# TensorE's expert tiles 24 to 47 as a loop of three rounds of eight tiles

### What is the reference?

```python
x = x + gnn(layernorm(x), src, dst, W_in, b_in, W_out, b_out)   # six diffusion steps over 103125 edges
xn = (layernorm(x) normalised again) * gamma + beta             # 3125 x 256
top_vals, top_idx = top_k(xn @ Wr + br, 2)
w = softmax(top_vals)
for e in range(8):
    h = gelu(xn @ W1[e] + b1[e])                                # 256 -> 512
    y = y + (h @ W2[e] + b2[e]) * w_full[..., e, None]          # 512 -> 256
x = x + y
```

### Which lines change?

TensorE's tiles 24 to 47 become the body of a loop of three rounds, each of eight tiles, with the tiles before and after it still written out. In the loop the values of the semaphore waits are the loop's register times 8 (or 16) plus a constant, and the index into the table is 8 times that register plus a constant. Each round reads the expert of its first tile and of the tile three before it at its start, and those of the next two past tiles within its first two tiles. The written-out part behind the loop begins with four reads, for tiles 45 to 48. The matmuls, their order and their waits are the same; no other engine's instructions are changed.

```diff
--- before.py
+++ after.py
@@ -415,6 +415,7 @@
         WG_AT, POS_AT, CNT_AT = 16, 64, 300
         TURN_AT = (T - 10, T - 5)
         F_CONST = 16 * 7
+        LOOPED = (24, 48)
 
         def turn_slot(w):
 
@@ -457,7 +458,7 @@
 
             def load(j, eng):
                 _, values = nc.values_load_multi_w_load_instructions(
-                    table[0:1, j:j + 1], engines=[eng.engine], min_val=0, max_val=most,
+                    table[0:1, bass.ds(j, 1)], engines=[eng.engine], min_val=0, max_val=most,
                     skip_runtime_bounds_check_because="a minimum with it made the table")
                 return values[0]
             return load
@@ -2067,9 +2068,13 @@
                 if m == T - 3:
                     positions(7, POS_AT, planes_a, oh_pos_a, (0, GA), True, True, 0).then_inc(S["tok_ps"], 1)
 
-            def transposed(j):
+            def on(n, i, each=1):
+
+                return n if i is None else each * i + n
+
+            def transposed(j, i=None):
                 u = j % FU
-                pe.wait_ge(g_in[u], 16 * (j // FU + 1))
+                pe.wait_ge(g_in[u], on(16 * (j // FU + 1), i, 16))
                 if j in (1, 2):
                     pe.wait_ge(S["psum_read"], LAST + T + 3 + j)
                 if 2 < j < 2 + LAG:
@@ -2148,7 +2153,7 @@
                         for low in range(2):
                             pe.lower_ap(w_block(past, 1, low, block * D, D))
 
-            def hidden(j, b, home):
+            def hidden(j, b, home, i=None):
                 u, r = j % FU, j % 2
                 if b == 0:
 
@@ -2157,7 +2162,7 @@
                     if j == 1:
                         pe.wait_ge(S["lg_ok"], T - 4)
 
-                    need(pe, S["gelu_ok"], j - 1)
+                    need(pe, S["gelu_ok"], on(j - 1, i, FU))
                 for n, (low, part) in enumerate(((0, 0), (0, 1), (1, 0))):
                     for k in range(DK):
                         at = k * H + b * 128
@@ -2167,31 +2172,57 @@
                 if b == HK - 1:
                     last.then_inc(S["ffn_h"], 1)
 
-            def result(j, b, part, alone):
+            def result(j, b, part, alone, i=None):
                 u, r = j % FU, j % 2
                 if b == 0:
-                    pe.wait_ge(S["hs_ok"], j + 1)
-                    need(pe, S["y_ok"], j - 1)
+                    pe.wait_ge(S["hs_ok"], on(j + 1, i, FU))
+                    need(pe, S["y_ok"], on(j - 1, i, FU))
                 if b == 0 and not alone:
-                    pe.wait_ge(S["xgT_ok"], j + LAG + 1)
+                    pe.wait_ge(S["xgT_ok"], on(j + LAG + 1, i, FU))
                 for n, (hp, low) in enumerate(((h_hi, 0), (h_hi, 1), (h_lo, 0))):
                     last = te.matmul(ps[:, 4 + r, 0:D], hp[u % FR][:, b, :],
                                      w_block(part, 1, low, b * D, D),
                                      start=(b == 0 and n == 0), stop=(b == HK - 1 and n == 2))
                 if b == HK - 1:
                     last.then_inc(S["ffn_y"], 1)
+
+            def eight_tiles(i):
+
+                def entry(n):
+                    return parts(FU * i + n, pe)
+                own, past = entry(LOOPED[0]), {n: entry(LOOPED[0] - LAG + n) for n in range(1)}
+                for n in range(FU):
+                    j = LOOPED[0] + n
+                    for b in range(HK):
+                        addresses(own, past[n], b)
+                        result(j - LAG, b, past[n], False, i)
+                        if b == 0:
+                            transposed(j + 2, i)
+                        hidden(j, b, own, i)
+                        if b == 0:
+                            if n + LAG < FU:
+                                past[n + LAG] = own
+                            if n + 1 < LAG:
+                                past[n + 1] = entry(j + 1 - LAG)
+                            if n + 1 < FU:
+                                own_next = entry(j + 1)
+                    own = own_next
             transposed_rows(T - 2)
             logits(T - 3)
             pe.wait_ge(S["tables_ok"], 1)
             pe.wait_ge(S["w_in"], 16 * 2 * NE)
-            ffn_tiles(pe, FT, FA, LAG, (parts,), HK, transposed, hidden, result, between, tables_ready, addresses)
-
-
-def ffn_tiles(eng, count, second, lag, tables, steps, transposed, hidden, result, between, tables_ready, addresses=None):
-
-
-    entries = {0: [load(0, eng) for load in tables]}
-    for j in range(count + lag):
+            ffn_tiles(pe, FT, FA, LAG, (parts,), HK, transposed, hidden, result, between, tables_ready, addresses, end=LOOPED[0])
+            with pe.Fori(0, (LOOPED[1] - LOOPED[0]) // FU) as i:
+                eight_tiles(i)
+            ffn_tiles(pe, FT, FA, LAG, (parts,), HK, transposed, hidden, result, between, tables_ready, addresses, first=LOOPED[1])
+
+
+def ffn_tiles(eng, count, second, lag, tables, steps, transposed, hidden, result, between, tables_ready, addresses=None, first=0, end=None):
+
+
+    end = count + lag if end is None else end
+    entries = {j: [load(j, eng) for load in tables] for j in range(max(0, first - lag), first + 1)}
+    for j in range(first, end):
         for b in range(steps):
             if addresses is not None:
                 addresses(*entries.get(j, (None,)), *entries.get(j - lag, (None,)), b)
@@ -2203,7 +2234,7 @@
                 hidden(j, b, *entries[j])
             if b == steps - 1 and j == 0:
                 transposed(2)
-            if b == 0 and j + 1 < count and j + 1 != second:
+            if b == 0 and j + 1 < min(count, end) and j + 1 != second:
                 entries[j + 1] = [load(j + 1, eng) for load in tables]
         entries.pop(j - lag, None)
         between(j)
```

### Where does the old version spend its time?

How to read it: one execution, slowest core, us unless ns; L and a number is a source line. 1 busy time by engine, 2 the same in 40 slices (tenths; PEclk the granted TensorE clock), 3 DMA queues, 4 the chain that set the end, 5 groups by cost and what they waited for, 6 DMA issues and landing times.

```text
span 1258.0 us, 26287 instructions
## 1 busy us (share of the span) xinstructions
PE 1169.9 (93%) x7856; PEld 824.2 (66%) x7856; DVE 701.9 (56%) x1425; ACT 418.4 (33%) x806; POOL 223.8 (18%) x278
## 2 busy tenths in 40 slices
PE   5798999999999999999999999998998988888884
PEld 3586766676666666666666666665665667878773
DVE  7888999993434334432454334432546667545466
ACT  1576666661000000000122021110222255656573
POOL 3000000000111111211000000000222255465552
PEclk8998999999999999999999999999999998999997
DMA  6111011014344333443343033311233322122456
GB/s 158 48 49 31 26 34 33 25 32 110 85 109 100 70 89 88 89 96 70 87 139 98 29 112 100 102 55 28 80 128 113 88 93 80 60 77 77 119 165 197
DMA packets 77196, 105.98 MB, mean 84 GB/s; under 512 B 13559, under 2 KB 62510, under 8 KB 76988
## 3 DMA queue, kind: packets, MB, share of 16 engines
q1 hardware_dynamic: 63997, 75.26, 19.9%
q0 software_dynamic: 11376, 25.55, 9.1%
q10 hardware_dynamic: 1740, 4.11, 1.3%
HBM read 77.00 MB, written 37.49 MB: 91 GB/s over the span
## 4 chain that ended last, share of the span: by engine, by line
PE 80%; DVE 9%; issue 4%; DMA 2%; ACT 2%; DVEq 1%; another core or an unknown queue 1%; ACTq 0%; POOL 0%; SPq 0%; POOLq 0%
PE ps L1997 43%; PE ps L2051 10%; PE ps L1975 7%; PE ps L2164 5%; PE ps L2178 5%; PE ps L1943 4%; DVE v_b L1236 4%; PE ps L1911 1%; DMA h_ring<-h_dram 1%; PE ps L2079 1%; ACT v_b L1081 1%; PE ps L1922 1%; DVE adj L1143 1%; PE ps L2107 1%
## 5 line engine op out<-in xcount | busy, mean ns | idle before, releaser
L1997 PE MATMUL ps<-v_a,adj 125*125 125x512 f16 x1375 | 297.3, 379 | 0.0
L1997 PE MATMUL ps<-v_b,adj 125*125 125x512 f16 x1250 | 270.2, 379 | 1.4 <-DVE v_b L1261 1.4
L1997 PEld LDWEIGHTS ps<-v_a,adj 125*125 (+1 forms) x1375 | 187.6, 136 | 109.0
L1997 PEld LDWEIGHTS ps<-v_b,adj 125*125 x1250 | 170.6, 136 | 100.8 <-issue 1.8
L956 ACT ACTIVATE t_hi<-ps,cinv 125x256 f32<-125x256 f32 x125 | 59.2, 474 | 458.2 <-PE ps L1997 401.8
L1243 DVE SCALAR_TENSOR_TENSOR t_hi<-ps,cinv,t_hi 125x256 f32<-125x256 f32 x125 | 60.3, 483 | 238.7 <-ACT t_hi L956 238.7
L1236 DVE TENSOR_TENSOR v_b<-v_b 125x2560 f16<-125x2560 f16 x125 | 180.3, 1487 | 6.3 <-PE ps L1943 5.6
L2051 PE MATMUL ps<-v_b,adj 125*125 125x512 f16 x625 | 143.5, 387 | 0.0
L931 ACT ACTIVATE adj<-ps 125x625 f32 (+1 forms) x125 | 112.2, 906 | 66.0 <-PE ps L1943 65.1
L2164 PE MATMUL ps<-v_b,adj 128*128 128x128 f16 x1344 | 116.8, 222 | 13.5 <-issue 12.5
L1975 PE MATMUL ps<-v_a,adj 125*125 125x512 f16 x500 | 122.8, 378 | 0.0
(11 more groups left out here) (279 smaller groups left out, 997.7 us busy)
## 6 DMA issues: line engine op xcount, KB each, us to landing
h_ring<-h_dram SPq DMA_DIRECT2D x125, 125.0 KB
v_a<-L_ffn_W SPq DMA_DIRECT2D x32, 256.0 KB, 3.3
v_b<-L_ffn_W SPq DMA_DIRECT2D x32, 256.0 KB, 3.3
adj<-w_dram SPq DMA_DIRECT2D x16, 512.0 KB
adj<-y_dram SPq DMA_DIRECT2D x8, 560.0 KB
w_dram<-w_hi SPq DMA_DIRECT2D x32, 128.0 KB, 1.9
hx_dram<-h_dram POOLq DMA_DIRECT2D x25, 125.0 KB, 2.4
hx_dram<-x POOLq DMA_DIRECT2D x25, 125.0 KB, 3.2
```

The lines of the kernel that those rows point to most:

```text
L1997: last = te.matmul(ps[0:NP, u, :], of_tile(adj[0:NP, 0:ADJ], i, u, a * NP, NP), source[:, a, :], start=(a == 0), stop=(a == T - 1))
```

### How fast was the old version?

| | before |
|---|---|
| median of three runs | 1258.68 us (1255.2 to 1259.18) |
| profiled execution | 1259.78 us, span 1258.0 us |
| TensorE busy | 1169.9 us, 93% of the span |
| expert tiles on TensorE | from about 1030 to 1241 us |
| mean granted TensorE clock | 0.975 |

### What did the forecast say?

TensorE was taken to bound the changed stretch. Register work at four places, 5 us, and computed waits, 4 us, less about 2 us falling into existing gaps, gave 7 us more: 1265.7 us, range 1257 to 1281 us.

### What happened to the run time?

The edit hardly moved the run time (+0.22%).

| | before | after |
|---|---|---|
| median of 42 runs each | 1257.69 us (1252.69 to 1261.37) | 1259.82 us (1255.64 to 1265.55) |
| ratio after : before | | 1.0022, 95% interval 1.0014 to 1.0030 |
| profiled execution: time, span | 1259.78 us, 1258.0 us | 1261.36 us, 1259.5 us |
| TensorE busy | 1169.9 us | 1175.0 us |
| mean granted TensorE clock, profiled execution | 0.975 | 0.973 |

The loop costs 0.22%, 2.1 us by the medians and 2.8 us by the ratio. One execution differs from the next by as much (the standard deviation of the changed kernel's runs is 2.2 us), so one pair of traces cannot carry so small a difference by its spans. It can show where idle time has moved.

A forecast was written before the change was run, and what follows sets the result against it.

The forecast's parts named there:

- The prediction's 7 us: Whole kernel: the added time forecast to reach the end, from register work at four places and computed waits.
- TensorE bounds the stretch and nearly all reaches the end: Changed stretch: TensorE, busy 27.0 and 27.5 of 30 us, sets the pace, so nearly all added time, 7 us, arrives.
- the computed waits I put at 0.15 us a tile, 24 tiles, 4 us: Looped tiles: some five computed wait values a tile cost 0.15 us a tile, 4 us over 24 tiles.
- 1.3 us at each of four places, 5 us: Three round heads and the loop's exit: jump, two reads and addresses do not quite hide, costing 1.3 us each, 5 us.
- about 2 us of this: Changed stretch: the part of the added register work that falls into gaps already there, about 2 us.
- The sequencer has little lead to spare: Changed stretch: TensorE's sequencer is barely ahead, as gaps such as 0.50 us at a tile's head show.
- The other side: Changed stretch: 7.9 us of "issue" are mostly late instructions, the repeated body comes sooner; half saved gives 1255 us.

The follow-up runs named there:

- the reads alone: Kernel before, all 56 tiles written out with constant waits and no jump, but with all table reads of the loop: 1257.38 us, ratio 0.9992 (0.9973 to 1.0011).
- shifted: Kernel before with 128 more instructions (256 repeated waits) at the start of TensorE's program: 1262.09 us, ratio 1.0039 (1.0020 to 1.0057).

### Why was the prediction right in direction and wrong in size?

**The main cause.** The kernel is slower by 0.22% because at the head of a round the jump, the table reads and the address registers keep TensorE's sequencer, which sends the matmuls, for longer than its lead over them: 2.15 us against 0.94 us at tile 40, a gap of 1.21 us. The gaps at tile heads from tile 24 to tile 48 rose from 1.35 to 3.73 us, 2.4 us, beside 2.1 to 2.8 us that the kernel lost. With the loop kept and the reads moved away from the heads these gaps were 0.22 us and the kernel took 1258.15 us, a ratio of 0.9996 (0.9980 to 1.0012) to the kernel before, where the loop as changed had 1.0022 (1.0014 to 1.0030). With thirty more sequencer instructions at the three heads, 9.5 us at the 0.106 us each, the loop took 1266.74 us, 11.0 us over its kernel before, some 8 us more than the loop's own cost. The prediction's 7 us was some three times the measured cost, and its likeliest outcome, slower by over 0.3% at 0.66, did not come; within 0.3%, at 0.24, did.

**"TensorE bounds the stretch and nearly all reaches the end"** came out in the sum for the thirty more instructions: 8 of 9.5 us arrived by the medians of four runs (some 6 and 8 us in the two runs at an unchanged mean clock of 0.974). The way there was not so plain: in the trace gaps within tiles fell by 5.3 us and the lower clock took 3.4 us more. For small pauses at every tile it was wrong: ten more sequencer instructions ahead of each of 24 tiles left 10.2 us of gaps at their heads, but the gaps within tiles fell by 7.2 us, and the kernel took 1258.87 us beside 1255.70 us, a ratio of 1.0028 (1.0008 to 1.0049).

**The step that failed: "the computed waits I put at 0.15 us a tile, 24 tiles, 4 us".** They cost nothing that could be measured. The trace has 42 such instructions in 24 tiles, most of 32 ns, and not five a tile. They run while matmuls are queued, but for two of them in the gap ahead of tile 40, some 0.2 us: the loop with all its computed waits and jumps, but no read at its heads, kept the time of before to 0.9996 (0.9980 to 1.0012). Without this term the prediction's own sum is 5 - 2 = 3 us, and 2.1 to 2.8 us was measured.

**"1.3 us at each of four places, 5 us"** was right in kind and too large, and the size was partly luck, as the gap of 0.50 us that it tripled was none of this kind. The gaps ahead of tiles 24, 32, 40 and 48 were 0.45, 0, 1.21 and 1.55 us, 3.2 us. Tile 48 had 0.92 us of that before, as TensorE's sequencer waited there for VectorE until 1209.40 us, so the change added 2.3 us. With the 0.9 us by which gaps within tiles fell, 1.8 us went into gaps that were there: "about 2 us of this" was sized well. Two reads and the addresses alone fit: written out without the jump they left no gap ahead of tile 40, and that kernel took 1257.38 us, a ratio of 0.9992 (0.9973 to 1.0011). Ahead of tile 32 even the jump was hidden: the granted clock was 0.57 from 1149 to 1153 us, and the sequencer had come 2.5 to 2.7 us ahead of the matmuls. Whether that head shows a gap where the clock falls elsewhere, no run tells.

**"The sequencer has little lead to spare"**, read from a gap of 0.50 us "at the head of a tile" at 1108.67 us, was misread. That matmul is in the middle of its tile, whose head is at 1104.44 us (the next is at 1109.99 us), and its gap is the last of a group, as the timeline of before shows; the sequencer's next addresses start only behind it, at 1108.84 us.

```profile
1104.44 0.49 PE L2178 MATMUL ps<-adj,v_b 128*128 x3
1104.77 0.39 PE L2079 MATMUL ps<-v_a,adj 128*128 128x128 f16 x4
...
1107.23 0.38 PE L2164 MATMUL ps<-v_b,adj 128*128 128x128 f16 x4 [0.86 <-issue]
1107.95 0.22 PE L2164 MATMUL ps<-v_b,adj 128*128 128x128 f16 x1 [0.34 <-issue]
1108.67 0.49 PE L2178 MATMUL ps<-adj,v_b 128*128 x3 [0.50 <-issue]
```

At heads with no such group before them the lead was 0.8 to 1.5 us, more than the 0.66 us of the addresses. With two reads put ahead of each of 24 tiles it still covered them at 11.

**The other side, that the "issue" gaps are a stream of instructions that comes late and a repeated body comes sooner,** did not show in the time. The instruction packets did vanish: these are the rows of the instruction queues between 1152 and 1205 us, before and after in turn:

```profile
q8 instruction: 4, 0.07, 0.6%
q14 instruction: 3, 0.02, 0.1%
```

```profile
q14 instruction: 4, 0.03, 0.2%
```

In the second and third round no packet of queue q8 came, but gaps within tiles went on. They took 3.6 us in these two rounds, and 4.2 us in the loop without reads at its heads, where the kernels written out (before, the reads alone, shifted) had 6.4, 5.8 and 5.0 us in the same tiles. The first round had 4.4 and 4.8 us where they had 2.6, 2.9 and 4.0 us, so that nothing was left of it in the sum; whether the missing packets saved a part in the later rounds stays open. The mean granted clock is no cause: 0.9745 over the runs of the changed kernel and 0.9747 over 35 runs of the kernel before.

Whether a read or a jump costs was thus not a matter of its length but of the sum at one place against the lead there. That it is the sum at the heads is shown by the two halves, each free alone within 0.12%, and by the sequencer's records at tiles 40 and 48. That no part of the 2 us comes from where the loop's body lies in memory is not shown by a time, as the kernel with 128 more instructions at its start lost 4.6 us ahead of this stage. Its trace speaks against it: the gaps within tiles moved and still took 9.0 us, and the 24 tiles took 85.2 us beside 85.0 us.

### What carries over to other kernels?

Register work of TensorE's sequencer was free here while queued matmuls covered it (0.8 to 1.5 us at most heads) and left a gap beyond that, so add up what stands in one place (jump, index, reads, addresses) and compare it with the lead of the sequencer, which the trace shows as the time between the sequencer's first record of a tile's head and the end of the last matmul ahead of it. In a loop, read for the next round within the last tile of this one and carry the values in registers; here the loop then cost nothing that could be told from noise (0.9980 to 1.0012). Do not take a gap marked "issue" for register work before the sequencer's own records have been read: the one ahead of tile 48 was a wait for VectorE. And before summing idle time, ask whether a new pause adds to the gaps that are there or takes their place.

### What did the runs show of the hardware?

**Gaps that come by count of instructions.** Between the starts of the groups of gaps within tiles, the trace of before has 268, 250, 310, 520 and 295 records of TensorE and its sequencer, within a fifth of 256 or twice that, with no semaphore wait on the matmuls that stop. The Trainium skill, in "Runtime: NRT & Kernel Launch", section "Instruction fetch mechanics", says that instructions come in blocks of 16 KiB, 256 instructions, that TensorE's memory for them holds 128 KiB, and that crossing a block is mostly hidden. The trace agrees with the size (each packet of q8 has 16 KiB) and with the loop's body staying in that memory (no packets in rounds two and three). If the groups are the crossings, which no run shows, then they are not hidden in this stage: between the heads of tiles 24 and 48 of before a group took 1.2 to 2.2 us, and in the loop's second and third round, which fetched nothing, groups of 0.4 to 1.7 us were left. What makes the groups, and why they shrink when TensorE pauses at each tile, stays open. The same section warns that a taken branch to instructions outside the current window of two pages, 32 KiB, stalls for their fetch. The loop's body has some 725 records, nearly three blocks, and still nothing was fetched at its two jumps back: their records took 0.21 and 0.23 us, and 0.08 us at the exit.

**A pause that costs again.** After the long gaps at the heads of the loop with thirty more instructions, the granted clock fell from 2.4 to 1.2 GHz for a while (stretches of that kernel; the clock is the third number from the end):

```profile
1130.00:1140.00 10.00, 10.00 (x119) 9.07 (x117) 2.21 (x4) 4.16 (x11) 3.22 (x4) 0.83 0.14 42
...
1160.00:1165.00 5.00, 4.29 (x36) 3.84 (x37) 1.24 (x2) 1.18 (x3) 1.75 (x2) 0.66 0.17 52
```

0.34 of 5 us and 0.17 of 10 us are 1.7 us lost each time, after gaps of 4.75 and 3.82 us (the 5 us are the later one). In the kernel with ten more instructions at each head, where gaps are short and even, the clock did not fall between the heads of tiles 24 and 48.
